# Four places for h, the gated output in yT's bytes, and another succession of the steps' pieces

### What does this kernel compute?

```python
# mixer, on x = layernorm(x)
xc, z = split(x @ in_proj_w.T)
u = causal_conv(xc, conv_w, 4 taps) + conv_b
dt = clip(sigmoid(u @ dt_w.T + dt_b), 1e-4, 1.0)
B, C = u @ B_w.T, u @ C_w.T
state = exp(clip(dt * A, -5, 5)) * state + dt * B * u + 1e-6   # for each token, 256 channels x 16 states
y = sum over states(state * C) + D * u
x1 = x + (y * silu(z)) @ out_w.T
# experts, on t = layernorm(x1)
shared = (silu(t @ sg.T) * (t @ su.T)) @ sd.T
p, idx = top_2(sigmoid(t @ router.T + bias));  p = p / sum(p)
out = x1 + shared + sum_k p_k * expert_idx_k(t)
```

### What does the change do?

h gets a fourth place. yz is no tensor of its own any more but a view of yT: a half of the gated output lies where TensorE has just read that half of y's copy. ScalarE's next copy into yT then waits for the output projection (op) of the group before instead of for its transposition (yb1). All five order tables are new, with the same pieces in each phase; of the tables the cut below shows TensorE's and VectorE's steady pair (phases 4 and 5) and the phases of GpSimd around the end (7 and 8).

```diff
-H_RING = 3
+H_RING = 4
@@ PE_ORDER, phases 4 and 5
-    ("U i0 N U X h G i1 N X yb0 G G h yb1 i0 G N i1 i0 xnT h u0 X i1 v0 U U op G i0 N N X h i1 U u1 i1 X",
-     "i0 v1 i0 h i1 xn2T G i0 X U U i0 logit h dt0 f0 i1 G h dt1 f1 N i0 N h N i1 X U h i0 G i1 X X G N",
-     "bc U i1 h z0 U i0 G G G i1 N X z1 i0 N cT i0 i1 U X i1 X U rank N h N U U wT0 h U N G h X X h wT1",
-     "X N i0 i1 G G i0 h i1 U i0 i1 N X G h",),
-    ("N h X X U G yb0 i0 G G X i1 h i0 xnT N i1 yb1 U i0 U G X h X u0 v0 i1 i0 i1 op h i0 u1 h i1 G U N",
-     "N v1 U N i0 xn2T h logit i1 i0 i1 h dt0 f0 X G G i0 G h i1 N i0 N dt1 U f1 i1 U X X N i1 U i0 h",
-     "rank bc N G U U i0 X U z0 h i1 N G G i0 G z1 X N U U i1 X i0 U h N cT h i1 N X h G i0 N wT0 G X U",
-     "i1 G i0 N X wT1 i1 X h U G X h N i0 i1 h",),
+    ("N h G i0 N X U i1 yb0 G X G G h N yb1 i0 U U G i1 i0 xnT h u0 i1 v0 U op i0 N X h X U N i1 X u1 i1",
+     "i0 v1 i0 G xn2T i1 h logit i0 h i1 U i1 N N i0 dt0 f0 X N h h G U dt1 X i0 G i0 U f1 h G i1 X i1 U",
+     "N bc X i0 z0 G N h i1 X U z1 i0 N G cT U i1 X X U i1 rank G h X U N N N h i0 U wT0 h G X X wT1 N U",
+     "i0 N i1 G i0 h h G i1 X G U i0 h i1",),
+    ("N h N i0 yb0 X G i1 G i0 xnT X X G X G U h yb1 h X i1 i0 u0 v0 N rank i1 U G i0 i1 op N U U h u1",
+     "v1 h U i0 i0 xn2T U i1 N logit G i1 i0 i0 dt0 f0 h N i1 G X h N U X dt1 i1 N h G U i0 U i1 f1 N X",
+     "bc h X i1 G N N U N X i0 i0 h z0 G X i1 U G i0 z1 U i0 i1 G h cT h X X N i1 h U G h U i0 wT0 i1 X",
+     "G i0 G U wT1 h N N i1 U h G X N i0 i1 X",),
@@ DVE_ORDER, phases 4 and 5
-    ("Q s0 P stats1 s1 t0 s0 t1 C Q s1 Q yd0 t0 t1 C yd1 C P s0 C s1 t0 s0 C P t1 C s1 t0 P t1 P x1 C s0",
-     "C t0 stats2 s1 s0 t1 t0 C P Q Q s1 P Q t1 s0 s1 lg s0 t0 t1 t0 r s1 Q Q s0 t1 t0 s1 s0 Q r P r C r",
-     "Q C P r t1 s1 t0 Q r t1 r s0 r P Q P s1 r t0 s0 t1 t0 Q C r Q s1 r r t1 r s0 r s1 r P C Q r P C r",
-     "r r r r r r P r r r t0 t1 P s0 s1 t0 s0 r t1 s1 t0 s0 s1 C t1 Q r t0 C r t1 P",),
-    ("P s0 Q stats1 s1 t0 r t1 Q r Q C r yd0 s0 s1 r P t0 r t1 s0 yd1 t0 s1 t1 r s0 P t0 s1 s0 t1 C r x1",
-     "C Q r t0 stats2 s1 P C r P r s0 r r r t1 s1 C t0 r s0 t1 Q C r P t0 C lg s1 s0 t1 s1 t0 s0 Q t1 s1",
-     "t0 P t1 s0 s1 t0 C Q P r C P r Q r t1 P s0 s1 r t0 t1 Q s0 P s1 r Q t0 Q s0 t1 r P P s1 P r Q r t0",
-     "C t1 s0 r r r Q Q C t0 Q s1 C s0 r t1 t0 s1 s0 s1 C P t1 t0 C r C C r t1 P Q",),
+    ("P s0 Q stats1 Q t0 Q s1 s0 P t1 s1 yd0 t0 C t1 P yd1 s0 t0 s1 s0 Q t1 s1 C t0 C P C P t1 x1 s0",
+     "stats2 t0 s1 s0 P t1 s1 Q t0 s0 t1 s1 lg Q C t0 Q t1 s0 s1 r Q t0 t1 P r s0 s1 C r t0 C r s0 P r",
+     "t1 P r C Q C t0 s1 r P s0 Q t1 r t0 r Q C r C s1 s0 Q t1 C C s1 Q C r P t0 r s0 r s1 r t1 r P Q r",
+     "P C r Q r Q r r P r r r r r r t0 t1 r s0 r t0 s1 r t1 s0 s1 P t0 t1 s0 s1 t0 P C t1",),
+    ("P s0 P stats1 r C r r r r Q Q s1 t0 C t1 yd0 r s0 s1 r t0 r t1 s0 yd1 C r t0 s1 t1 s0 t0 s1 s0 t1",
+     "Q x1 r t0 P stats2 P s1 s0 t1 P r s1 t0 s0 r t1 lg t0 Q C s1 Q s0 t1 Q t0 s1 C P s0 t1 t0 P Q C s1",
+     "P s0 P C P t1 s1 r r t0 Q t1 s0 C r r Q s1 t0 r s0 r Q t1 s1 r s0 P C r Q t0 C t1 P P Q C s1 P r r",
+     "C t0 t1 s0 s1 Q P r t0 t1 s0 s1 t0 r r C s0 Q C t1 r r C r r Q s1 t0 C P t1 Q",),
@@ POOL_ORDER, phases 7 and 8
-    ("S d S c gate0 C c gate1 d S c S C c S c d clip0 S d S ln2 d C S C clip1 c c d d S C S C d c S S S",
-     "C w0 C c d c C C d S d c d d C c C d d C ln1 w1 c c c d C C c S S C",),
-    ("gate0 gate1 S S C C ln2 C C C S C S C C C S C S S S C S S C S S S C C C S C S S",),
+    ("S c d ln1 S S c C gate0 d C gate1 c S d c S C C C C c d C C S d c ln2 S c S d S d d C S c c d C S",
+     "d c C clip0 c c d S S c d c w0 d C S C d clip1 C C c w1 d c S d S C",),
+    ("C gate0 C C gate1 S S S ln2 C C S C C S S C S S S S C S C C C S C C S S S C C S",),
@@ build
-        yz = sb("yz", [P, HALVES, TOK])
+        yz = [yT[:, :, half * P:(half + 1) * P] for half in range(HALVES)]
@@ GpSimd
             def gate(g, half):
                 pool.wait_ge(misc_emptied, misc_at[f"yb{half}", g])
-                pool.tensor_tensor(yz[:, half], yz[:, half], sz[:, g % 2, half], ALU.mult).then_inc(yz_ready, 1)
+                pool.tensor_tensor(yz[half], yz[half], sz[:, g % 2, half].rearrange("p (c t) -> p c t", c=CHUNKS), ALU.mult).then_inc(yz_ready, 1)
@@ ScalarE, empty_y
                 if pair == 0:
-                    at_least(act, misc_in_psum, misc_at["yb1", g - 1] if g else 0)
+                    at_least(act, misc_in_psum, misc_at["op", g - 1] if g else 0)
                 act.activation(yT[:, 2 * pair:2 * pair + 2], p_y[pair][:], ACT.Copy).then_inc(y_emptied, 1)
@@ TensorE, op
-                            mm = pe.matmul(bank[:, c * DM:(c + 1) * DM], yz[:, half, c * P:(c + 1) * P],
+                            mm = pe.matmul(bank[:, c * DM:(c + 1) * DM], yz[half][:, c],
                                            wout_sb[:, half], start=half == 0, stop=half == HALVES - 1)
@@ VectorE, skip_input
-                dve.scalar_tensor_tensor(yz[:, half], u_sb[:, g % U_RING, half], chan_sb[:, half, NS + 2:NS + 3],
-                                         p_misc[:], ALU.mult, ALU.add).then_inc(misc_emptied, 1)
+                dve.scalar_tensor_tensor(yz[half], u_sb[:, g % U_RING, half].rearrange("p (c t) -> p c t", c=CHUNKS),
+                                         chan_sb[:, half, NS + 2:NS + 3],
+                                         p_misc[:].rearrange("p (c t) -> p c t", c=CHUNKS), ALU.mult, ALU.add).then_inc(misc_emptied, 1)
```

### What does the profiler show before the change?

The page is one execution under the profiler, slowest core; times in us unless marked ns, Lnnn a source line. Parts: engine busy times, 40 slices in busy tenths (PEclk is TensorE's granted clock), DMA queues, the critical chain, the costliest instruction groups (busy, mean ns, idle before and its releaser), DMA issues.

```text
span 1240.5 us, 25656 instructions
## 1 busy us (share of the span) xinstructions
PE 1120.5 (90%) x8213; PEld 955.2 (77%) x8213; DVE 1113.4 (90%) x1852; ACT 896.8 (72%) x1508; POOL 892.0 (72%) x1177
## 2 busy tenths in 40 slices
PE   7878887899989999999989999999989999899982
PEld 4556666678887878788787988788887988789882
DVE  1999999999999999999999999999999999898432
ACT  3785858477888878687787878778787878785320
POOL 3656475865678895888868895888868885885644
PEclk9899999999999999999999999999999999899997
DMA  6433332356655556466665567556755556768883
GB/s 187 127 108 88 82 85 82 112 157 197 213 164 173 169 186 221 132 182 210 212 180 165 169 182 213 158 173 196 225 175 166 177 180 203 228 209 252 294 274 91
DMA packets 159894, 217.13 MB, mean 175 GB/s; under 512 B 15376, under 2 KB 90000, under 8 KB 159760
## 3 DMA queue, kind: packets, MB, share of 16 engines
q1 hardware_dynamic: 146672, 196.26, 51.5%
q0 software_dynamic: 8192, 16.79, 4.4%
q10 hardware_dynamic: 4896, 2.43, 0.7%
HBM read 186.26 MB, written 29.16 MB: 174 GB/s over the span
## 4 chain that ended last, share of the span: by engine, by line
PE 37%; DVE 21%; issue 16%; POOL 13%; ACT 9%; DMA 3%; POOLq 0%; SPq 0%; DVEq 0%; ACTq 0%
DVE p_db L1481 11%; PE p_y L1242 6%; DVE h L1492 6%; PE p_db L1226 6%; PE p_misc L1251 4%; POOL xs_dram L950 4%; PE p_gu L1402 3%; PE p_gu L1393 3%; ACT dA L1043 3%; POOL ysel L964 3%; PE p_gu L1414 2%; POOL dBT L916 2%; PE p_misc L1306 1%; PE p_misc L1262 1%; PE p_misc L1332 1%
## 5 line engine op out<-in xcount | busy, mean ns | idle before, releaser
L1481 DVE TENSOR_TENSOR_SCAN p_db<-dA,p_db 128x512 f32<-128x512 f32 x512 | 609.6, 1213 | 32.6 <-PE p_db L1226 24.2
L1043 ACT ACTIVATE dA<-dt_sb,A_sb 128x510 f32<-128x510 f32 x512 | 332.0, 711 | 19.8 <-DVE p_db L1481 18.7
L1492 DVE TENSOR_TENSOR h<-p_db,c_wide 128x512 f32<-128x512 f32 x512 | 335.3, 676 | 2.5 <-DMA c_wide<-rows_dram 0.9
L916 POOL TENSOR_SCALAR dBT<-wT,bcT 128x256 f32<-128x256 f32 x512 | 245.4, 479 | 86.3 <-PE p_db L1226 18.4
L1226 PE MATMUL p_db<-ident,dBT 128*128 128x128 f32 x1536 | 229.8, 279 | 51.6 <-DVE h L1492 38.4
L1242 PE MATMUL p_y<-ident,h 128*128 128x128 f32 x2048 | 264.9, 274 | 0.4 <-DVE h L1492 0.4
L1226 PEld LDWEIGHTS p_db<-ident,dBT 128*128 128x128 f32 x1536 | 179.2, 143 | 106.7 <-issue 77.6
L1242 PEld LDWEIGHTS p_y<-ident,h 128*128 128x128 f32 x2048 | 233.8, 142 | 13.3 <-issue 10.0
L950 POOL DMA_INDIRECT xs_dram<-xn,slot x128 | 126.6, 989 | 99.9 <-issue 44.6
L905 POOL TENSOR_TENSOR dBT<-w_sb,b_wide 128x1024 f32<-128x1024 f32 x64 | 151.5, 2367 | 26.8 <-ACT dA L1043 10.5
L964 POOL DMA_INDIRECT ysel<-ys_dram,slot x128 | 123.6, 965 | 53.7 <-issue 33.8
(11 more groups left out here) (211 smaller groups left out, 1588.9 us busy)
## 6 DMA issues: line engine op xcount, KB each, us to landing
c_wide<-rows_dram SPq DMA_DIRECT2D x256, 256.0 KB, 4.0
wring<-w_moe_dram SPq DMA_DIRECT2D x169, 384.0 KB, 4.3
b_wide<-rows_dram SPq DMA_DIRECT2D x64, 256.0 KB, 4.7
xt<-xs_dram SPq DMA_DIRECT2D x41, 256.0 KB, 4.3
ys_dram<-yo SPq DMA_DIRECT2D x34, 256.0 KB
dA<-w_moe_dram SPq DMA_DIRECT2D x12, 384.0 KB, 5.5
x_sb<-x_dram SPq DMA_DIRECT2D x16, 256.0 KB, 4.2
out_dram<-x SPq DMA_DIRECT2D x15, 256.0 KB, 5.4
```

Of the source, the lines that this page charges most:

```text
L916: op = pool.tensor_scalar(dBT[:, j % DBT_RING, c], wT[:, g % 2, c], bcT[:, g % 2, 0, c, n:n + 1], STATE_EPS, ALU.mult, ALU.add)
L1043: act.activation(dst[:, :, 1:], src[:, :, 1:], ACT.Exp, scale=A_sb[:, half, n:n + 1]).then_inc(exp_done, 1)
L1481: dve.tensor_tensor_scan(input_bank(j, half)[:], dA[:, j % DA_RING, half], input_bank(j, half)[:], 0.0, ALU.mult, ALU.add).then_inc(scan_d ...
L1492: dve.tensor_tensor(h[:, j % H_RING, half], input_bank(j, half)[:], c_wide[:, j % C_RING], ALU.mult).then_inc(times_c, 1)
```

### What were the times without the change?

| | |
|---|---|
| median of 3 runs | 1241.95 us |
| the profiled execution, its own time | 1242.85 us |
| span of its profile | 1240.5 us |
| VectorE (DVE) busy | 1113.4 us, 90% |
| TensorE (PE) busy | 1120.5 us, 90% |
| ScalarE (ACT) busy | 896.8 us, 72% |
| GpSimd (POOL) busy | 892.0 us, 72% |
| mean granted TensorE clock | 0.982 |
| HBM traffic | 186.26 MB read, 29.16 MB written |

### Did it help?

About level: a run takes 0.35% more time than it did.

| | before | changed |
|---|---|---|
| median of 20 runs | 1244.13 us (1240.83 to 1246.44) | 1248.08 us (1244.39 to 1251.67) |
| ratio, 95% interval | | 1.0035 (1.0026 to 1.0044) |
| the profiled execution, its own time | 1242.85 us | 1250.39 us |
| span of its profile | 1240.5 us | 1248.1 us |
| VectorE busy | 1113.4 us | 1125.2 us |

The kernel became 0.35% slower, about 4 us; the two profiled executions lie 7.6 us apart, further than the medians. VectorE is idle 4.2 us less, as was hoped, and busy 11.8 us more, with the same 1852 instructions.

What follows compares the result with a forecast made beforehand. The prediction took VectorE to bound the kernel, with its busy time unchanged. Taking 4 us off its waits from 200 to 1058 us and one in the first 200 gave 1242 - 5 = 1237 us, between 1227 and 1249.

Steps and rivals of the forecast that it cites:

- What bounds the kernel: Between 40 and about 1140 us: VectorE bounds, about 97% busy from 200 to 1058 us, TensorE next with roughly 95%.
- The step that failed: Whole kernel: no operation is taken away, so VectorE's 1113 us of busy time should stay within a microsecond or two.
- The gain: VectorE's waits for p_db, hm, x1 and the clamp: 4 us less from 200 to 1058 us, one more before 200.
- The tail: The 105 us after 1136: gate, scatters and second layer norm keep their succession, so nothing was counted.
- The fourth place for h and the gated output in yT's bytes: Multiplication into h shows no wait for TensorE's earlier sum; the place only frees the order; yz only moves to other bytes.
- The strongest way to the other side: In-order stalls of 0.5 us in each of 16 steps, last group's chain 2 us later: 1252 us; slower by over 0.5%: 0.13.

### Why was the prediction wrong?

The measured cause: the new order tables put small VectorE operations of the routing, with both inputs in SBUF, under running GpSimd instructions, which hold them to their end. The main one, a 128x64 comparison, took 2.1 us instead of 0.2 to 0.3 in each of four steps: it began 0.34 us into a GpSimd product of 2.35 us. Moving this one piece behind two scans, and nothing else, took the kernel from 1.0035 of the time before (1.0026 to 1.0044) to 0.9939 (0.9922 to 0.9955), 12 us; moving the same piece of the kernel before under the product made that one 1.0060 (1.0040 to 1.0081).

- What bounds the kernel: said was VectorE, 97% busy from 200 to 1058 us. This stands; where moving one piece took 11.1 us of held time off VectorE, the kernel became 12 us faster.
- The step that failed: "VectorE's 1113 us of busy time should stay within a microsecond or two", since the operations are the same. It rose to 1125.2 us. The count and the work of the operations were the same, but the time of an operation depends on what GpSimd does beside it. By the measure of held time (duration beyond the usual for the same shape) VectorE lost 7.0 us before and 20.7 us after; the difference, 13.7 us, is more than the whole of the predicted gain of 5. The sign was to be seen beforehand in the kernel before: there nm<-mv, four elements wide, took 349 ns on average beside 162 for its sister rs<-mv, mainly since in one case of 1.9 us and four of 1.0 us it ran under a GpSimd instruction.
- The gain: said were 4 us of VectorE's waits from 200 to 1058 us, 1 us before and none in the tail. The size was about right by luck, for the places were wrong. Idle time of VectorE fell by 4.2 us: it fell in step 15 and the tail (by 2.2 and 2.9 us), stayed at 25.7 us in steps 3 to 14 (25.9 before), and rose by about a microsecond before step 3. With the piece moved it fell by 9.6 us in all, 3.5 of them in steps 3 to 14, and the kernel was 7.4 us faster than before. So the order had more to give than forecast, and the held time took it back.
- The tail: said was that gate, scatters and second layer norm keep their succession, so nothing was counted. The diff shows otherwise: in phase 8 GpSimd has three additions (C) ahead of the second half of the gate and three scatters or gathers (S) instead of two ahead of ln2, and in phase 7 ln1 goes from near the end to the fourth place. The tail became 2.8 us shorter (100.0 to 97.3 us); which of these pieces did it was not separated.
- The fourth place for h and the gated output in yT's bytes: said was that no wait hangs on them. Right: with the old tables they gave a ratio of 1.0002 (0.9991 to 1.0013), and the moved piece gained as much with three places (0.9931) as with four (0.9939).
- The strongest way to the other side was said to be stalls between engines in their fixed orders, of 0.5 us a step, and a later start of the last group. The direction came, by another way: of VectorE's waits from 200 to 1058 us those at p_db (by 3.1 us), for c_wide (by 1.0) and at the gated output (by 0.9) grew, and those for the expert tiles (hm), the residual (x1) and the clamp gave 4.3 us back.
- TensorE's clock: its time at the lower of its two levels rose within the spans from 45.9 us to 62.1. That isn't the main cause. In the kernel before with its piece moved under the product it was 48.3 us, 2.5 more, none of it from step 4 to step 14, and the time rose by 7.7 us. And steps 10 and 12, in which the clock was granted in full in all three traces, took 147.6 us together before, 150.8 changed and 144.8 with the piece moved, with 1.6, 6.8 and 1.0 us of held time. Over the whole kernel the time at the lower level fell from 62.1 to 51.1 us when the piece was moved out, so a part of the 12 us gained may be the clock's; how large it is wasn't separated.

The rule behind it is told by the Trainium skill, page "SBUF — State Buffer", section "Who interferes with whom": "A DVE instruction with two SBUF inputs contends with a GpSimd instruction that reads SBUF", and the shared port is an exclusive lock for which the order of issue decides who blocks. The traces agree for the main case: the two-input comparison begins after GpSimd's product and ends 0.08 us after it. In one case the starts on record give the other order: in step 15 of the changed kernel a 128x32 comparison began 0.28 us before GpSimd's product, while an indirect transfer of GpSimd was running, and yet it lasted 2.71 us, until 0.06 us after the product. How it came to wait for the product is not shown.

### What carries over to other kernels?

When pieces are put in another order, the sum of busy time is not a constant: before moving small VectorE operations with two SBUF inputs, look at what GpSimd runs beside the new place, and put scans or products that read PSUM there instead. A mean duration far above that of the same shape elsewhere, with no idle time before it, is the sign; the list of waits doesn't show it. Cutting the long GpSimd instruction shortens the hold but costs GpSimd time of its own (2369 ns became four times 731), and the kernel stayed at 1.0039 of the time before, so moving the short operation was the better cure.

### What did the runs show of the hardware?

Which VectorE operations are held is sharp in the changed kernel's trace. Inside GpSimd's 128x1024 product, 72 scans (one input in PSUM) began and took 1.20 to 1.23 us, and 60 multiplications of a PSUM bank with c_wide took 0.67 to 0.69: no different from elsewhere. A reduction of 64 elements, with one SBUF input, isn't held either, while the comparisons ahead of it are. VectorE and then GpSimd in step 6:

```profile
473.11 0.54 DVE L1543 TENSOR_TENSOR key<-rest,top 128x64 f32<-128x64 f32 x1
473.57 0.68 DVE L1491 TENSOR_TENSOR h<-p_db,c_wide 128x512 f32<-128x512 f32 x1
474.18 0.84 DVE L1546 TENSOR_TENSOR key<-key,rank 128x64 f32<-128x64 f32 x1
475.05 0.22 DVE L1549 TENSOR_REDUCE win<-key 128x8 f32<-128x64 f32 x1
```

```profile
472.96 0.62 POOL L921 TENSOR_SCALAR dt_sb<-dt_sb 128x512 f32<-128x512 f32 x1 [1.49 <-ACT dt_sb L1091]
473.66 1.27 POOL L930 TENSOR_TENSOR w_sb<-dt_sb,u_sb 128x512 f32<-128x512 f32 x1
474.90 2.34 POOL L904 TENSOR_TENSOR dBT<-w_sb,b_wide 128x1024 f32<-128x1024 f32 x1
```

The first comparison is held by the clip of dt (0.54 instead of 0.2 us), the second by w, to 0.09 us after its end (0.84), and the reduction runs in 0.22 us within the product. A VectorE tensor_scalar with one input can be held too: nm<-mv took 0.99 us in the kernel before, to the end of GpSimd's 1.27 us addition. The comparison of step 15 named above, beside GpSimd's pieces, reads:

```profile
1118.79 2.71 DVE L1551 TENSOR_TENSOR hit<-key,win 128x32 f32<-128x32 f32 x1
```

```profile
1118.11 0.94 POOL L963 DMA_INDIRECT ysel<-ys_dram,slot  x1 [0.31 <-issue]
1119.07 2.37 POOL L904 TENSOR_TENSOR dBT<-w_sb,b_wide 128x1024 f32<-128x1024 f32 x1
```

And one hold breeds others: 1.9 us of delay at 461 us brought the two above at 473 and 474 us, which were gone (0.2 us each) once the first was.
